# Two norms in halves, loads and GpSimd's splits reordered, last keys in half-precision parts: a four-layer kernel on eight cores

## The chip, the cores and the metric

One Trainium2 chip, eight of its cores. Each core takes 8 of the 64 sequences of 32 tokens, that is 256 tokens of 256 features, and runs the whole network on them; the cores exchange nothing, and each of them loads all the weights. The metric is the device time in microseconds of the slowest core; the median of three runs is given. A core has TensorE (PE), VectorE (DVE), ScalarE (ACT), GpSimd (POOL) and SyncE (SP), each with its own queue of instructions that run in order; they wait for one another through semaphores.

## The reference

Four layers with residuals, all in float32. Only what the change touches is shown whole.

```
# L0: transformer block with conditioning (16 heads of 128, MLP of 1024)
ada = cond @ ada_w + ada_b          # shift1, scale1, gate1, shift2, scale2, gate2
x1  = ln(x) * (1 + scale1) + shift1
q, k, v = split(x1 @ qkv_w + qkv_b)
y   = x + gate1 * (softmax(q k^T / sqrt(128)) v @ out_w + out_b)
y   = y + gate2 * (gelu((ln(y) * (1 + scale2) + shift2) @ w1 + b1) @ w2 + b2)
x   = x + y
# L1: GRU over 32 steps, state starts at cond
x   = x + states(x)
# L2: 8 blocks of 4 tokens, summed; keys of the blocks attend to one query
blk  = x.reshape(B, 8, 4, 256).sum(2);  keys = blk @ Wk.T
s    = (keys / rms(keys) * rms_w) @ query;  a = softmax(s)
proj = (sum_n a_n blk_n) @ Wo.T
x   = x + layernorm(x + proj) * gamma + beta
# L3: 32 Runge-Kutta steps of a coupled oscillator driven by x; tanh(q) @ coupling.T four times a step
x   = x + trace_of_q
```

## The kernel before

Activations lie with features on partitions (two chunks of 128, c or kc = 0 and 1) and tokens along the free axis; x_all is [128, 2, 256].

**Precision in parts.** A float32 product in L0 is made of three faster ones: each operand is split into a high part (ACT's Copy, or GpSimd's or DVE's) and a low part (what is left), and `three` (L410) issues high x high, low x high, high x low. The splits of weights are spread over engines: ACT makes W_hi, DVE makes the low part of chunk 0 (`weights_low`), GpSimd that of chunk 1 (L1573), and GpSimd alone splits out_w (wosp), ffn_w1 and ffn_w2 (fsp), w_ih (ihsp) and the coupling matrix (J_h, jsp). The recurrences use fp16 parts in the same way.

**Stages.** First norm 1. Then four units of four heads each: a unit projects q, k and v, makes the scores of its heads, and sums the output projection of the unit before it (`attend`, `head_sum`). PE runs this list in order, and within a unit the order is `project_qk(u, 0)`, for u of 2 and more `head_sum(u-2, 3)`, the eight conditioning products of that unit (`ada_tiles`), and then the other heads. The six vectors of ada are made two at the start (SCALE1, SHIFT1), one in each of units 1 to 3 (GATE1, SCALE2, SHIFT2: the table ADA_UNIT) and one after attention (GATE2). The first third of ada_w is loaded on its own; the other 1024 KB come as one transfer, for which PE waits in unit 1 (ld_ada2). Then residual, norm 2, the FFN, the GRU loop, the pooled layer and the Runge-Kutta loop.

**Loads.** All are issued by SP in a list: x, cond, the small vectors, the first part of ada_w, qkv_w of unit 0 in three parts, unit 1, out_w 0, unit 2, out_w 1, the rest of ada_w, four late matrices (w_hh, Wk, Wo, coupling), out_w 2, unit 3, out_w 3, the two halves of ffn_w1, ffn_w2, w_ih. SP waits ahead of a load whose place is still in use.

**A norm** (`norm`, `center`, `modulate`, `high`, `low`) is a chain over engines on 256 tokens at a time: PE sums over features with a matrix of 1/256 (`stat`), DVE subtracts the mean, ACT squares, PE sums again, ACT takes exp(-0.5 ln(var)), DVE multiplies and adds the conditioning, ACT copies the high part, DVE makes the low part. In norm 1 GpSimd does chunk 1 of the multiplications.

**Idle matmuls.** `keep_busy(n)` issues n matmuls on a zeroed tile. Their numbers are in IDLE (seven places) and FILL (norm 1).

**Between the loops.** After the last GRU step DVE finishes the last block sum, PE makes the keys of blocks 6 and 7 in f32 (`block_product`), ACT and DVE make the scores and the softmax, PE the projection of blocks 5 to 7, and DVE adds it to the centred rows (yt, in PARTS of 8 and 24 steps). ACT squares, PE sums the variances, ACT takes ln and exp (frs), DVE scales the first 8 rows and adds them to Dr, the drive of L3. ACT then loads the table for tanh and the Runge-Kutta loop begins.

Of the kernel before, what the change touches and what calls it, by code (L numbers as in the profile page):

```python
# [4 lines left out]
F32 = mybir.dt.float32  # L5
# [9 lines left out]
P = 128  # L15
# [68 lines left out]
IDLE = (25, 14, 16, 24, 18, 48, 16)  # L84
# [16 lines left out]
FILL = 9  # L101

# [34 lines left out]
LAST_STATE = gru_at(T - 1, "h1")  # L137


def build(nc, xT, small, cond, ada_w, qkv_w, out_w, ffn_w1, ffn_w2, w_ih, w_hh, wk, wo, coup, out):  # L140
# [16 lines left out]
    with ctx:  # L157
# [34 lines left out]
        assert r_end <= perm + 2 * slot + HU * D * 4  # L192

# [12 lines left out]
        (hp, gi_b, l_end) = row(  # L206
            l_end, ("hp", [P, 2, CB, 3], F16), ("gi_b", [P, 2, T, 2, CB], F16))
# [18 lines left out]
        VB, STAT, IDLE_BANK = (QB[0], KB[0]), SB, KB[1]  # L226
        UP = (0, 1, 2)
        ADA_BANK = {SCALE1: OB[1], SHIFT1: OB[0], GATE1: SB, SCALE2: SB, SHIFT2: SB, GATE2: OB[0]}
        ADA_UNIT = {1: GATE1, 2: SCALE2, 3: SHIFT2}
# [4 lines left out]
        LAST_KEY_BANK, SCORE_BANK, RMS_BANK, MEAN_BANK, VAR_BANK = 5, 6, 0, 1, (3, 2)  # L234
# [6 lines left out]
        def sem(name):  # L241
            return ctx.enter_context(nc.semaphore(name))

        ld_x, ld_small, ld_ada, ld_ada2, ld_ffn2, ld_ih, ld_late, stored = (sem(n) for n in (
            "ld_x", "ld_small", "ld_ada", "ld_ada2", "ld_ffn2", "ld_ih", "ld_late", "stored"))
# [11 lines left out]
        gru_pe, gru_act, gru_dve, gru_out, gru_set, blk_s, blk_p, split_s, id_s, gi_dn, gi_hi, gi_part, hh_dn, jsp, eye_s, bhn_s, wom_s, pp0, rk_set, idle_s, first_q, first_k, hh_hi, first_hi, first_v, mod_pool, gi_late, brz_s = (sem(n) for n in (  # L257
            "gru_pe", "gru_act", "gru_dve", "gru_out", "gru_set", "blk_s", "blk_p", "split_s", "id_s", "gi_dn", "gi_hi", "gi_part", "hh_dn", "jsp", "eye_s",
# [3 lines left out]
        l_pe, l_dve, l_act, l_prep, rk_pe, rk_act, rk_dve, rk_pool, drv, last_row, mean_pe, centred, keys_pe, keys_act, rest_rows, beta_s, first_rows, gi_left, in_first, brp_s = (sem(n) for n in (  # L262
            "l_pe", "l_dve", "l_act", "l_prep", "rk_pe", "rk_act", "rk_dve", "rk_pool", "drv", "last_row", "mean_pe", "centred", "keys_pe",
            "keys_act", "rest_rows", "beta_s", "first_rows", "gi_left", "in_first", "brp_s"))
# [6 lines left out]

        def ada_rows(which, c):

            return ada[:, 2 * which + c, :].unsqueeze(2).to_broadcast([P, B, T])

# [78 lines left out]
        def _(sp):  # L354
# [1393 lines left out]
```

## Time and profile before

| | us |
|---|---|
| median of three runs | 310.26 (309.45 to 311.25) |
| the profiled execution | 309.13 |
| its span on the slowest core (core 1) | 307.4 |
| spans of the eight cores | 305.7 to 307.4 |
| attention, norm 1 included (to the last head sum) | about 89 |
| residual, norm 2, FFN | 89 to 110 |
| GRU loop | 112 to 168 |
| pooled layer | 168 to 181 |
| Runge-Kutta loop | 181 to 307 |

Busy over the whole span: PE 78%, DVE 73%, POOL 43%, ACT 38%. These are means over stages with different limits, so each stage is read by itself. The profile shows core 1. Its times are microseconds from the first instruction; a line such as L428 is a line of the kernel before, and where a helper issues the instruction it is the helper's line. "[5.30 <-DMA ada_sb<-ada_w]" behind an instruction says that its engine sat idle for 5.30 us ahead of it and that the end of this transfer released it.

### The profile page before, as it was taken

The numbers are of one execution on the slowest core, as the hardware profiler recorded it, in microseconds if no ns is written. First come the engines' busy times: TensorE is split into PE (matmuls) and PEld (weight loads), VectorE is DVE, ScalarE is ACT, GpSimd is POOL, SyncE is SP. The second block draws the span as 40 slices with busy tenths as digits, with TensorE's granted clock in tenths as the row PEclk, the third lists the DMA queues.
The fourth block names the chain that finished last, engine by engine and source line by source line (L and its number), as shares of the span: only waits on it lengthen the run. The fifth ranks groups of instructions, "written<-read, shape, count | busy, mean of one in ns | idle before, by whom it ended". The sixth has DMA issues, their size and how long they took to land.

```text
span 307.4 us, 11362 instructions; the slowest of 8 cores (305.7 to 307.4 us)
## 1 busy us (share of the span) xinstructions
PE 240.3 (78%) x4357; PEld 215.1 (70%) x4357; DVE 224.2 (73%) x1328; ACT 117.5 (38%) x540; POOL 133.6 (43%) x338
## 2 busy tenths in 40 slices
PE   7893999999999989988998866566666666666664
PEld 6983889898889978878987755455555555555553
DVE  3744367756655566655555469999999999999997
ACT  2662254434216545433335154432333333333331
POOL 3669479959502313232223016533333333333331
PEclk9798599999999995555555555555555555555555
DMA  6999982400000000000000000000000000000000
GB/s 133 305 310 308 337 293 84 158 3 2 0 2 0 2 3 3 2 4 3 2 4 4 0 0 3 3 3 11 3 3 3 11 3 3 3 11 3 3 3 11
DMA packets 5158, 15.72 MB, mean 51 GB/s; under 512 B 1008, under 2 KB 1392, under 8 KB 4976
## 3 DMA queue, kind: packets, MB, share of 16 engines
q1 hardware_dynamic: 5104, 15.00, 15.4%
q8 instruction: 34, 0.56, 0.7%
q14 instruction: 20, 0.16, 0.2%
HBM read 14.74 MB, written 0.26 MB: 49 GB/s over the span
## 4 chain that ended last, share of the span: by engine, by line
DVE 45%; PE 38%; DMA 6%; issue 5%; ACT 3%; POOL 1%; SPq 1%; DVEq 0%; ACTq 0%
PE ps L415 13%; PE ps L693 8%; DVE ps L1423 6%; DMA ada_sb<-ada_w 6%; DVE ps L1428 5%; DVE cubed L1437 4%; DVE th_h L1417 4%; DVE cubic L1433 4%; PE ps L703 2%; PE ps L710 2%; PE ps L507 2%; PE ps L661 2%; PE ps L428 2%; DVE s_p L1478 2%; DVE s_p L1466 2%
## 5 line engine op out<-in xcount | busy, mean ns | idle before, releaser
L811 PE MATMUL ps<-th_h,J_h 128*128 128x8 f16 x2048 | 77.7, 170 | 48.1 <-ACT th_h L1045 47.5
L811 PEld LDWEIGHTS ps<-th_h,J_h 128*128 128x128 f16 x2048 | 66.6, 105 | 59.4 <-ACT th_h L1045 58.3
L1045 ACT ACTIVATE th_h<-ps 128x16 f16<-128x16 f32 x127 | 23.4, 184 | 82.4 <-DVE ps L1423 82.3
L1437 DVE TENSOR_TENSOR_SCAN cubed<-cubic 128x64 f32<-128x64 f32 x128 | 36.3, 284 | 0.0
L693 PE MATMUL ps<-hp,hh_b 128*128 128x8 f16 x768 | 32.9, 170 | 1.6 <-DVE hp L1333 1.4
L1655 POOL TENSOR_TENSOR V__146<-Pp,Kt 128x64 f32<-128x64 f32 x32 | 10.2, 318 | 49.6 <-DVE Pp L1492 49.6
L693 PEld LDWEIGHTS ps<-hp,hh_b 128*128 128x128 f16 x768 | 27.7, 104 | 4.9 <-DVE hp L1333 1.8
L1423 DVE SCALAR_TENSOR_TENSOR ps<-ps,cubed 128x16 f32<-128x16 f32 x127 | 23.4, 185 | 1.1
L1625 POOL TENSOR_TENSOR xtb<-xtb,terms__116 128x16 f32<-128x16 f32 x32 | 7.3, 228 | 38.1 <-DVE terms__116 L1336 38.0
L1428 DVE SCALAR_TENSOR_TENSOR ps<-ps,cubed 128x16 f32<-128x16 f32 x127 | 23.5, 185 | 0.1
L1417 DVE TENSOR_TENSOR th_h<-ps,th_h 128x16 f16<-128x16 f32 x127 | 21.9, 172 | 1.0 <-ACT ps L1047 1.0
L1047 ACT ACTIVATE ps<-ps 128x16 f32<-128x16 f32 x127 | 21.4, 168 | 0.1
L1325 DVE TENSOR_TENSOR_SCAN ps<-chain,ps 128x48 f32<-128x48 f32 x32 | 8.4, 262 | 16.3 <-ACT chain L980 15.3
L1433 DVE SCALAR_TENSOR_TENSOR cubic<-ps,cubed 128x48 f32<-128x48 f32 x96 | 20.1, 209 | 0.0
L415 PE MATMUL ps<-x_hi,W_hi 128*128 128x256 f32 x60 | 19.2, 319 | 0.1
L415 PE MATMUL ps<-x_hi,W_lo 128*128 128x256 f32 x60 | 17.8, 297 | 0.0
L415 PE MATMUL ps<-x_lo,W_hi 128*128 128x256 f32 x60 | 17.7, 295 | 0.0
L526 PE MATMUL ps<-idle 128*128 128x128 bf16 x205 | 15.4, 241 | 1.0 <-DVE idle L1057 1.0
L703 PE MATMUL ps<-hp,hh_b 128*128 128x8 f16 (+1 forms) x256 | 15.9, 180 | 0.0
L1101 DVE TENSOR_SCALAR qk<-ps,vec 128x256 f32<-128x256 f32 x16 | 7.7, 483 | 11.0 <-PE ps L415 10.1
L980 ACT ACTIVATE chain<-ps 128x16 f32<-128x16 f32 x32 | 6.2, 193 | 24.9 <-PE ps L693 24.7
L870 ACT ACTIVATE qk<-ps,vec 128x256 f32<-128x256 f32 x16 | 7.6, 474 | 20.7 <-PE ps L415 19.8
(238 smaller groups left out, 686.4 us busy)
## 6 DMA issues: line engine op xcount, KB each, us to landing
raw<-qkv_w SPq DMA_DIRECT2D x6, 768.0 KB, 11.3
raw_wo<-out_w SPq DMA_DIRECT2D x4, 512.0 KB, 10.8
raw<-qkv_w SPq DMA_DIRECT2D x3, 512.0 KB, 8.1
ada_sb<-ada_w SPq DMA_DIRECT2D x1, 1024.0 KB, 13.1
f_raw<-ffn_w SPq DMA_DIRECT2D x2, 512.0 KB, 8.9
f_raw<-ffn_w SPq DMA_DIRECT2D x1, 1024.0 KB, 6.0
hh<-w_hh SPq DMA_DIRECT2D x1, 768.0 KB, 13.7
ih_raw<-w_ih SPq DMA_DIRECT2D x1, 768.0 KB, 4.8
```

Source lines behind the costliest of these rows:

```text
L415: r = pe.matmul(out_, lhsT, rhs, start=first and i == 0, stop=last and i == n - 1, skip_group_check=skip)
L526: pe.matmul(ps[:, IDLE_BANK, 0:P], idle[:, :], idle[:, :], start=True, stop=True)
L693: r = pe.matmul(gate_sum(gate, t)[:, c, :], hh_b[:, w_, k, ms], hp[:, part, k * B:k * B + B, 2], start=False, stop=part == 1 and k == KC - ...
L703: r = pe.matmul(state_sums(t)[:, 0:n, c * B:c * B + B], hh_b[:, w_, k, ms], hp[:, 0:n, k * B:k * B + B, 2], start=False, stop=w_ == 0 and ...
L811: return pe.matmul(to[:, c * B:c * B + B], J_h[:, w_, kk, c * P:c * P + P], th_h[:, k % 2, part, kk * B:kk * B + B], start=first, stop=las ...
L1045: act.activation(th_h[:, k % 2, 0, :], before, ACT.Tanh).then_inc(rk_act, 1)
L1047: act.activation(th_ps, point, ACT.Tanh).then_inc(rk_act, 1)
L1417: inc(TT(th_h[:, k % 2, 1, :], th_ps if t or k > 1 else th[:, :], th_h[:, k % 2, 0, :], Su))
L1423: inc(STT(before, high_part, scale, wz, M, Ad))
L1428: inc(STT(point, couplings(k), scale, wz, M, Ad))
L1433: inc(STT(places(k + 1), couplings(k).unsqueeze(2).to_broadcast(shape), scale, wz.unsqueeze(2).to_broadcast(shape), M, Ad))
L1437: inc(dve.tensor_tensor_scan(flat(cubed[:, :, :]), factors(k), addends(k), 0.0, M, Ad))
```

## The change

Seven edits, made together.

1. **Loads.** The first part of ada_w (512 KB) is issued from ACT's queue at the start, ahead of ACT's table load. The rest comes in two pieces, GATE1 (256 KB) and the other three vectors (768 KB), with unit 3's weights between them; out_w 2 goes before the four late matrices.
2. **Conditioning products.** GATE1 is made in unit 2, SCALE2 in unit 3, SHIFT2 after attention; none in unit 1.
3. **GpSimd's order.** In unit 2 the coupling split (J_h) and the ffn_w1 splits are no longer ahead of or behind the weight splits; they come in unit 3, and the ffn_w2 split after unit 3's out_w split.
4. **Norms in halves.** Every step of both norms is issued for tokens 0 to 127 and 128 to 255 on its own, and so is the residual addition ahead of norm 2. The two halves use two regions of banks (`mean(i)`, `variance(i)`).
5. **Idle matmuls.** IDLE goes from (25, 14, 16, 24, 18, 48, 16) to (25, 2, 16, 6, 2, 22, 16).
6. **Last keys in fp16 parts.** GpSimd splits Wk and wo_c into fp16 parts (wk_p, wo_p), and the sums of blocks 5, 6 and the known three quarters of block 7 (bh). PE multiplies what is known first, then the last state's parts hp, which DVE now makes in the last step too, and projects right behind the keys. 24 small fp16 matmuls for the known parts and 24 for the last state replace 8 f32 products.
7. **Drive.** The pooled row addition, the squares and the sums of the 24 late rows are split by feature chunk, the two chunks' squares are added on DVE, and PE sums them in one product; the second exponential moves into the first Runge-Kutta step; only the first row of the drive is made ahead of the loop, the other seven in it.

```diff
-IDLE = (25, 14, 16, 24, 18, 48, 16)
+IDLE = (25, 2, 16, 6, 2, 22, 16)
...
-        ADA_UNIT = {1: GATE1, 2: SCALE2, 3: SHIFT2}
+        ADA_UNIT = {2: GATE1, 3: SCALE2}
...
-            sp.dma_start(ada_sb[:, :, 0:first], ada_w[:, :, 0:first]).then_inc(ld_ada, 16)
...
-            sp.dma_start(ada_sb[:, :, first:], ada_w[:, :, first:]).then_inc(ld_ada2, 16)
+            for own in (slice(2 * P * GATE1, 2 * P * GATE1 + 2 * P), slice(2 * P * SHIFT2, 12 * P)):
+                sp.dma_start(ada_sb[:, :, own], ada_w[:, :, own]).then_inc(ld_ada2 if own.start == 2 * P * GATE1 else ld_ada3, 16)
+                if own.start == 2 * P * GATE1:
+                    load_unit(3)
+            load_wo(2)
             for dst, src in ((hh, w_hh), (wk_sb, wk), (wo_sb, wo), (cp, coup)):
                 sp.dma_start(dst[:, :, :], src).then_inc(ld_late, 16)
-            load_wo(2)
-            load_unit(3)
             load_wo(3)
...
-            stat([x_all[:, c, :] for c in range(KC)], ps[:, STAT, 0:TOK]).then_inc(ln_pe, 1)
+            for i in range(2):
+                stat([x_all[:, c, half(i)] for c in range(KC)], mean(i)).then_inc(ln_pe, 1)
             keep_busy(IDLE[1])
-            pe.wait_ge(sqd, KC)
-            stat([sq[:, c, :] for c in range(KC)], ps[:, STAT, TOK:2 * TOK]).then_inc(ln_pe, 1)
+            for i in range(2):
+                pe.wait_ge(sqd, KC * (i + 1))
+                stat([sq[:, c, half(i)] for c in range(KC)], variance(i)).then_inc(ln_pe, 1)
...
-                if u:
+                if u in ADA_UNIT:
                     pe.wait_ge(soft, at(u - 1, SOFT, "sub"))
-                    if u == 1:
-                        pe.wait_ge(ld_ada2, 16)
+                    pe.wait_ge(ld_ada2 if u == 2 else ld_ada3, 16)
                     ada_tiles(ADA_UNIT[u])
...
-            pe.wait_ge(blk_s, 1)
-            for i in range(KC * KC):
-                r = block_product(last_key_ps, wk_sb, i, KEY_BLOCKS, NBLK)
-            r.then_inc(l_pe, 1)
+            pe.wait_ge(bh_s, 6)
+            pe.wait_ge(wp_s, 4)
+            known_part(*last_blocks[0])
+            pe.wait_ge(keys_act, 2)
+            known_part(*last_blocks[1])
+            pe.wait_ge(gru_dve, gru_at(T - 1, "h1"))
+            last_state(last_key_ps, wk_p, 1, 0)
+            last_state(last_key_ps, wk_p, 0, 0)
+            pe.wait_ge(gru_dve, gru_at(T - 1, "h2"))
+            last_state(last_key_ps, wk_p, 0, 1).then_inc(l_pe, 1)
+            last_state(proj_ps, wo_p, 1, 0)
+            last_state(proj_ps, wo_p, 0, 0)
+            last_state(proj_ps, wo_p, 0, 1).then_inc(l_pe, 1)
...
+            first = ADA_FIRST * P
+            act.dma_start(ada_sb[:, :, 0:first], ada_w[:, :, 0:first]).then_inc(ld_ada, 16)
...
+            log(0)
+            root(0)
+            log(1)
             act.preload_act_table_set(EXP_TANH)
...
+                    if (t, k) == (0, 2):
+                        root(1)
...
+            for i in range(2):
+                for c in range(KC):
+                    dve.wait_ge(gated, c + 1)
+                    TT(x_all[:, c, half(i)], x_all[:, c, half(i)], sq[:, c, half(i)], Ad).then_inc(gated, 1)
+            ada_add(SHIFT2)
+            center(2)
...
+            step(TT(yt[:, early, :, :], yt[:, early, :, :], awo[:, :, :].unsqueeze(1).to_broadcast([P, ROWS, KC, B]), Ad))
+            for c in range(KC):
+                step(TT(yt[:, late, c, :], yt[:, late, c, :], awo[:, c, :].unsqueeze(1).to_broadcast([P, n_late, B]), Ad))
+            rk_start()
+
+            dve.wait_ge(l_dve, 16)
+            TT(yt2[:, late, 1, :], yt[:, late, 1, :], yt[:, late, 1, :], M).then_inc(sq_s, 1)
+            dve.wait_ge(l_act, 6)
+            dve.wait_ge(sq_s, 1)
+            step(TT(yt2[:, late, 0, :], yt2[:, late, 0, :], yt2[:, late, 1, :], Ad))
...
+            drive(slice(0, 1), 18)
...
+                if t == 0:
+                    drive(slice(1, ROWS), 19)
...
-                if u == 2:
-
-                    pool.wait_ge(ld_late, 64)
-                    TS(J_h[:, 0, :, :], cp[:, :, :], 1.0, None, M).then_inc(jsp, 1)
...
-                if u == 2:
+                if u == NU - 1:
+                    pool.wait_ge(ld_late, 64)
+                    TS(J_h[:, 0, :, :], cp[:, :, :], 1.0, None, M).then_inc(jsp, 1)
                     pool.wait_ge(jsp, 1)
...
+            pool.wait_ge(wosp, NU)
+            for i, (into, src) in enumerate(((wk_p, wk_sb), (wo_p, wo_c))):
+                if i:
+                    pool.wait_ge(l_prep, 5)
+                TS(into[:, 0, :, :], src[:, :, :], 1.0, None, M).then_inc(wp_s, 1)
+                pool.wait_ge(wp_s, 2 * i + 1)
+                TT(into[:, 1, :, :], src[:, :, :], into[:, 0, :, :], Su).then_inc(wp_s, 1)
```

## Rows read from the trace of the kernel before

**Rows 1.** Stages: length, busy us by engine, granted clock, DMA share, GB/s
```profile
18.00:36.00 18.00, 12.63 (x112) 10.83 (x111) 6.08 (x14) 7.12 (x15) 11.78 (x9) 0.78 1.00 318
...
190.00:307.40 117.40, 71.53 (x1892) 61.29 (x1892) 114.12 (x919) 36.80 (x240) 45.78 (x178) 0.50 0.02 5
```

**Rows 2.** Timeline of PE, the conditioning products of units 1, 2, 3: start, us
```profile
31.46 1.85 PE L428 MATMUL ps<-cnd,ada_sb 128*128 128x8 f32 x8 [5.30 <-DMA ada_sb<-ada_w]
...
50.72 0.95 PE L428 MATMUL ps<-cnd,ada_sb 128*128 128x8 f32 x8
...
66.83 0.96 PE L428 MATMUL ps<-cnd,ada_sb 128*128 128x8 f32 x8
```

**Rows 3.** The same on core 7, unit 1
```profile
30.87 1.72 PE L428 MATMUL ps<-cnd,ada_sb 128*128 128x8 f32 x8 [4.24 <-DMA ada_sb<-ada_w]
```

**Rows 4.** Half a microsecond of unit 1, columns as in rows 1
```profile
33.50:34.00 0.50, 0.50 (x4) 0.50 (x4) 0.20 (x2) 0.00 (x0) 0.00 (x0) 0.50 1.24 352
```

**Rows 5.** The chain that ended last: first projection after L428, units 1 and 2
```profile
33.31 2.76 PE ps L415 x12
...
51.67 1.53 PE ps L415 x12
```

**Rows 6.** Timeline of norm 1
```profile
3.87 1.49 POOL L1533 TENSOR_SCALAR xo<-x_all 128x512 f32<-128x512 f32 x1 [3.37 <-DMA x_all<-xT]
...
8.56 0.42 DVE L1072 TENSOR_TENSOR xc<-xc,rs 128x256 f32<-128x256 f32 x1 [2.67 <-ACT rs L840]
...
10.33 0.63 ACT L895 ACTIVATE W_hi<-raw 128x512 fp32r<-128x512 f32 x1 [1.80 <-DMA raw<-qkv_w]
```

**Rows 7.** Timeline of residual, norm 2 and the FFN's start
```profile
89.93 0.75 DVE L1230 TENSOR_TENSOR x_all<-x_all,sq 128x256 f32<-128x256 f32 x2
...
94.94 2.84 PE L526 MATMUL ps<-idle 128*128 128x128 bf16 x48
95.28 0.76 DVE L1072 TENSOR_TENSOR xc<-xc,rs 128x256 f32<-128x256 f32 x2 [1.61 <-ACT rs L840]
...
97.68 0.38 PE L415 MATMUL ps<-x_hi,f_hi 128*128 128x256 f32 x1
```

**Rows 8.** Timeline of the last GRU step and the pooled layer
```profile
167.00 0.46 PE L693 MATMUL ps<-hp,hh_b 128*128 128x8 f16 x12
...
167.17 0.22 POOL L1623 TENSOR_TENSOR blk_part<-blk_part,xtb 128x16 f32<-128x16 f32 x1
...
168.66 1.89 PE L710 MATMUL ps<-blk,wk_sb 128*128 128x16 f32 x8 [1.20 <-DVE blk L1354]
...
174.71 0.29 DVE L1380 TENSOR_TENSOR s_bp<-ps,s_at 128x128 f32<-128x128 f32 x1 [0.47 <-PE ps L710]
...
175.88 0.29 DVE L1391 TENSOR_TENSOR yt<-yt,awo 128x128 f32<-128x128 f32 x1
176.09 0.28 DVE L1311 TENSOR_TENSOR yt<-xtb,ps 128x128 f32<-128x128 f32 x1
...
176.41 0.56 DVE L1391 TENSOR_TENSOR yt<-yt,awo 128x384 f32<-128x384 f32 x1
...
176.57 2.65 PE L802 MATMUL ps<-yt,ones 128*128 128x64 f32 x8 [0.98 <-ACT yt L1017]
...
180.10 1.28 ACT L1023 ACT_TABLE_LOAD   x1
```

**Rows 9.** Timeline of POOL, units 1 and 2, and ahead of the GRU loop
```profile
29.46 2.48 POOL L1522 TENSOR_TENSOR wo_lo<-raw_wo,wo_hi 128x512 fp32r<-128x512 f32 x2
36.10 1.49 POOL L1570 TENSOR_SCALAR J_h<-cp 128x512 f16<-128x512 f32 x1 [4.16 <-DMA cp<-coup]
37.56 4.21 POOL L1573 TENSOR_TENSOR W_lo<-raw,W_hi 128x512 fp32r<-128x512 f32 x3
...
112.11 1.09 POOL L1614 TENSOR_TENSOR xtb<-ysc,xo 128x176 f32<-128x176 f32 x2 [9.06 <-DVE ysc L1274]
```

**Rows 10.** One microsecond of the start, columns as in rows 1
```profile
4.00:5.00 1.00, 1.00 (x6) 0.80 (x7) 0.00 (x0) 0.00 (x0) 1.00 (x1) 1.00 0.81 80
```

More of the change, by code:

```diff
@@ L798, in _ @@
             r.then_inc(l_pe, 1)
-            for i, rows in enumerate(PARTS):
-                pe.wait_ge(l_act, 5 + i)
-                for c in range(KC):
-                    r = pe.matmul(variances(i), ones[:, :], yt2[:, rows, c, :], start=c == 0, stop=c == KC - 1)
-                r.then_inc(l_pe, 1)
+            pe.wait_ge(l_act, 5)
+            for c in range(KC):
+                r = pe.matmul(variances(0), ones[:, :], yt2[:, PARTS[0], c, :], start=c == 0, stop=c == KC - 1)
+            r.then_inc(l_pe, 1)
+            pe.wait_ge(l_dve, 17)
+            pe.matmul(variances(1), ones[:, :], yt2[:, PARTS[1], 0, :], start=True, stop=True).then_inc(l_pe, 1)
             pe.wait_ge(jsp, 2)
@@ L1296, in _ @@
             scaled_ffn(early)
-            dve.wait_ge(gated, 6)
+            dve.wait_ge(gated, 8)
             for c in range(KC):
@@ L1389, in _ @@
-            dve.wait_ge(l_dve, 12)
-            def pooled(rows):
-                step(TT(yt[:, rows, :, :], yt[:, rows, :, :], awo[:, :, :].unsqueeze(1).to_broadcast([P, rows.stop - rows.start, KC, B]), Ad))
-            pooled(PARTS[0])
-            dve.wait_ge(l_pe, 5)
-            step(centre(T - ROWS, ps[:, MEAN_BANK, 0:ROWS * B]))
-            dve.wait_ge(l_dve, 14)
-            pooled(PARTS[1])
-            dve.wait_ge(l_act, 8)
-            for c in range(KC):
-                r = STT(yt2[:, 0:ROWS, c, :], yt[:, 0:ROWS, c, :], gb[:, c:c + 1], frs[:, 0:ROWS, :], M, M)
@@ L1402, in _ @@
-            step(r)
-            dve.wait_ge(l_prep, 9)
-            dve.wait_ge(l_dve, 16)
-            TT(Dr[:, 0:ROWS, :, :], Dr[:, 0:ROWS, :, :], yt2[:, 0:ROWS, :, :], Ad).then_inc(drv, 1)
+            dve.wait_ge(l_dve, 13)
+            early, late = PARTS
+            n_late = late.stop - late.start
+            step(TT(yt[:, early, :, :], yt[:, early, :, :], awo[:, :, :].unsqueeze(1).to_broadcast([P, ROWS, KC, B]), Ad))
+            for c in range(KC):
+                step(TT(yt[:, late, c, :], yt[:, late, c, :], awo[:, c, :].unsqueeze(1).to_broadcast([P, n_late, B]), Ad))
@@ new lines, in _, with drive @@
+            rk_start()
[4 more added lines that the diff above has]
+            step(TT(yt2[:, late, 0, :], yt2[:, late, 0, :], yt2[:, late, 1, :], Ad))
+            def drive(rows, n):
+                for c in range(KC):
+                    r = STT(yt2[:, rows, c, :], yt[:, rows, c, :], gb[:, c:c + 1], frs[:, rows, :], M, M)
+                step(r)
+                dve.wait_ge(l_dve, n)
+                TT(Dr[:, rows, :, :], Dr[:, rows, :, :], yt2[:, rows, :, :], Ad).then_inc(drv, 1)
```

299 lines of the change are left out of this document (175 added, 124 removed).

## The prediction, made before the changed kernel ran

> **What bounds the kernel now.** I began with the busy time by stage [rows 1]. From 190 us on DVE is busy for 114.12 of 117.40 us: a time loop with no slack, whose body from its second step on the diff leaves alone. The gated loop before it is a chain of short steps that it also leaves alone, but for the last one. So the change can gain only before those loops (attention, the norms) and between them. In the stretch 18 to 36 us DMA is busy all the time at 318 GB/s and PE only 12.63 of 18.00 us: there PE waits for a load. The PE timeline names it [rows 2]: the eight conditioning products (L428) of unit 1 start at 31.46 after 5.30 us of idling for ada_w; core 7 idles only 4.24 us [rows 3]. That the pause costs more than itself is read from the granted clock: it is 0.50, the lower of the two levels (1.2 instead of 2.4 GHz), two microseconds after work has resumed [rows 4], and the same twelve projection matmuls take 2.76 us in unit 1 and 1.53 us in unit 2 [rows 5]. The other two regions are short chains of one instruction per engine, where each engine waits for the last: the norms [rows 6, 7] and the pooled stage between the loops [rows 8].
>
> **Part 1: ada_w in pieces, its products in units 2 and 3.** Unit 1 no longer waits for it. What goes: 5.30 us of idling; the eight products themselves in unit 1 (0.95 us, at the duration they have in unit 2); and the slow restart. From L428 of unit 1 to that of unit 2 PE takes 50.72 - 31.46 = 19.26 us, from there to the one of unit 3 66.83 - 50.72 = 16.11 us, with equal work in both; so the lower clock costs 3.15 us. Sum 9.40 us on core 1. Other cores idle up to 1 us less, and the slowest core sets the time: I take **9.1**. Upper bound 9.4; lower bound 5.3, the pause alone, if unit 1 finds other waits.
>
> What is late next? Unit 1 needs nothing new. Unit 2 needs its weights and their low parts by its start: 16.11 us less the L428 products and the head sum that open a unit, so some 14 us after 26.2, about 40. POOL makes half of the low parts [rows 9]: its output-weight splits end at 31.94, then it idled 4.16 us for the coupling matrix and only at 37.56 began 4.21 us of low parts. The change takes the coupling split (1.49 us) and that wait from in front of them, so they end near 36.2, four ahead of PE. Unit 3's weights move ahead of most of ada_w and of 1.5 MB of later weights: one 768 KB piece more stands before their end than stood before ada_w's landing near 31.4, 2.5 us at 318 GB/s, so 33.9, before unit 2 starts. SP waits at their place for unit 1's splits, which end near 26, while 768 KB issued earlier (output weights and the second ada piece) still move: the queue does not run dry. POOL then waits for unit 0's last head sum (about 41) before it can split the third output weights, and behind that stand unit 3's low parts: 3.6 and 4.3 us, done near 50, six before PE's unit 3 at about 56. The FFN's and input splits fall behind those; the same work with less idling between ends no later than before, when PE did not wait for it. All this costs nothing while these covers hold; where the smallest of them (four) is overrun, unit 2 waits the difference.
>
> **Part 2: norm 1.** The first ada_w piece goes to ACT's queue and starts about 1.4 us earlier, beside x. For: between 4 and 5 us the DMA engines are 0.81 busy but move 80 GB/s [rows 10], a hole that earlier transfers fill, and the first weights, which ACT awaited until 10.33 [rows 6], come sooner. Against: x (landed by 3.87) now shares the engines. If ada's 512 KB went fully before its end, x would come 524 KB / 318 GB/s = 1.6 us later; if not at all, 0. I take the middle, 0.8, as both start together. In halves rs comes about 2.9 us after x (the schedule of part 3) instead of 4.7 (8.56 less 3.87), so x_lo and DVE's four weight splits move by about 1 us; POOL's three operations become six of half the size, and the weight splits may still wait for data. Take **0.5**; bounds -0.8 (x late, and the halves gain nothing) and +1.3.
>
> The Trainium skill bears on this placement (DMA: Bandwidth & Descriptors, section Issuing engines are not separate DMA queues): transfers started by different engines run on the same 16 DMA engines and interleave, and a second issuer saves only issuing time. By that alone x pays the 1.6 us whole, and norm 1 gives -0.3 instead of 0.5; the hole in [rows 10] is why I do not take it so.
>
> **Part 3: norm 2 in halves.** Before: residual add on DVE from 89.93, mean, centre, square, variance, logarithm, exponential, then the rs multiplication at 95.28 and the first FFN matmul at 97.68 [rows 7]. DVE handles 256 elements in 0.38 us (0.76 for two); operations of 128 elements start 0.21 us apart [rows 8] (175.88 and 176.09). So a half is ready after two starts and one duration, 0.5, instead of 0.75 us; a pair of PE's statistics products I take as half, 0.6. First half: add ready 90.43, mean 91.1, centre 91.7, square 92.05, variance 92.7, root 93.45; second half 0.65 later. DVE starts at 93.45 instead of 95.28, 1.83 sooner, then has twelve half operations (12 x 0.21 = 2.5 us) where 2.40 passed before: 1.7 net, **1.5** taken. Bounds 0 (fixed costs eat it) and 1.9. PE's idle matmuls drop from 24, 18 and 48 to 6, 2 and 22; the 48 took 2.84 us and would end after x_lo in the new order, 22 end near 95.5, before it (96.1). The SHIFT2 products (0.95 us) stand where idle matmuls stood.
>
> **Part 4: last keys in fp16 parts, and the drive.** Before: eight f32 passes take 1.89 us from 168.66; the projection's eight stand after the scores and hold DVE until 174.71 [rows 8]. Now 24 matmuls on known parts run first. They wait for POOL's split of the last block: three dependent operations of 0.22 us from 167.17 with a hand-over after each, done near 168.05; DVE's half-precision state comes at the same time. Twelve fp16 matmuls took 0.46 us [rows 8] (at 167.00): 24 near 0.8, the next twelve 0.46, so keys near 169.3 instead of 170.55, **1.2** gained. Score work then ends 1.2 earlier, and DVE no longer waits for the projection behind it: 173.3 instead of 174.71, another 0.2. From there to the loop: the first addition at 174.5, the two late halves until 175.3, a square and a sum on DVE (0.36 each, between the 0.29 us of 128 and the 0.56 us of 384 elements) until 176.2, and of the variances' eight passes (2.65 us from 176.57) only two long ones remain at the end, 0.8: 177.1 instead of 179.22. The logarithm ends at 177.6; the second exponential moves into the loop behind ACT's table load (1.28 us, from 180.10 before), so the first tanh comes at 178.9 instead of 181.4. So **2.5** for the part; bounds 1.2 (only the keys) and 3.0. The drive of seven more rows lands on DVE while it waits for that tanh; of its 0.6 us about 0.1 shows.
>
> POOL's four fp16 splits of wk and wo_c stand ahead of its addition at 112.11, on which the gated loop's later inputs hang; before that POOL idled 9.06 us [rows 9]. Four operations of 512 elements at 1.6 at most (1.49 for the coupling's) are 6.4: hidden; uncovered, they would cost up to that.
>
> **Sum.** 9.1 + 0.5 + 1.5 + 2.5 = 13.6 us. The profiled execution took 309.13 us (span 307.4): 295.5. The median of the runs before, 310.26, is 1.1 above it, so **296.5** is my median.
>
> **Rivals.**
> *The halves give nothing.* An operation on half the tokens costs more than half, and more semaphores pass. For: 0.21 against 0.38 us. Against: the norms are hand-overs, not throughput. Both norms 0: 298.5. Chance 0.13.
> *The pause comes back elsewhere.* POOL or a load is late in units 1 to 3; POOL is the candidate, with its margin of four. Only the pause's 5.3 us is kept, 3.8 less: 300.3. Chance 0.12.
> *The clock falls early.* In norm 1 x is later and fourteen idle matmuls shrink to two, so PE pauses more and unit 0 starts at the lower level. The restart in [rows 5] cost 3.15 us, and norm 1 goes to its lower bound, 1.3 less: 301. Norm 2 with fewer idle matmuls is the same mechanism at the FFN, at a like price. Against: there real work now fills part of the gaps. Chance 0.10.
> *Slower.* The lower level holds through units 0 to 3, because PE, fed late by POOL, pauses in each. PE work at half speed takes twice its time, so it decides from 13.6 us of such work, most of a unit; over two units (32 us) the time is 296.5 + 32 = 329. Against: units 2 and 3 keep 16.11 us with POOL as loaded. Chance 0.03.
>
> **Numbers.** The forecast, 294 to 298, has 0.60. The range 294 to 300.5 takes in the first two rivals as well, 0.85 together, and leaves out the clock's two. A change under 0.5% (1.6 us) could hardly be told from none: it would need mishaps that sum to 12 us, the remaining 0.02; slower 0.03; faster 0.95.
>
> **What would show it.** Right: L428 in units 2, 3 and after attention with no idling before it, that of unit 2 near 41; granted clock 1.00 through attention; first FFN matmul about 6.2 us after the residual add (7.75 before); keys ready about 1.2 us sooner after the last state; the loop's first tanh another 1.3 sooner. Wrong: PE idling over 1 us in units 1 to 3 for POOL's low parts or a load; x landing after 5.5 us; a granted clock of 0.50 in unit 0 or the FFN; POOL's late addition setting the gated loop's pace.

## The result and the profile after

The changed kernel takes 300.09 us (median of four runs, 299.93 to 300.24); beside it the kernel before took 310.29. The ratio is 0.967, with a 95% interval of 0.9642 to 0.9699: faster by 3.3%. The forecast was 296.5, the range 294 to 300.5; the time lies at the range's upper end. The profiled execution took 299.93 us with a span of 298.1 on core 6, the slowest; the other seven cores have 294.9 to 296.2. So of the 13.6 us of the sum, 9.3 came on the slowest core (307.4 less 298.1); the spans of the other seven fell by 9.9 to 12.2 each. Core 6 alone is 2 us behind the rest in this execution; in the other three, two or three cores lie 1 to 3 us behind.

Where they came and went, each stage read from the same instruction in both traces (core 1 before, core 6 after), in us:

| stage | before | after | gain | predicted |
|---|---|---|---|---|
| start to unit 0's first projection | 13.41 | 15.98 | -2.57 | +0.5 |
| from there to unit 2's conditioning products | 37.31 | 27.61 | +9.70 | +9.1 |
| to the residual add | 39.21 | 40.03 | -0.82 | 0 |
| to the first FFN matmul | 7.75 | 6.28 | +1.47 | +1.5 |
| to the first scaled FFN output | 12.01 | 12.30 | -0.29 | 0 |
| to the last state of the gated loop | 58.28 | 58.70 | -0.42 | 0 |
| to the second loop's first tanh | 13.42 | 10.83 | +2.59 | +2.5 |
| to the end | 126.01 | 126.37 | -0.36 | 0 to -0.1 |
| sum | | | 9.30 | 13.6 |

Three rows are near the forecast; one has the wrong sign, and of four small losses only one was priced, at up to 0.1. I read PE's timeline of core 6 first (start, duration, in brackets the idle time ahead and what ended it).

```profile
5.94 1.50 PE L441 MATMUL ps<-sq,ones 128*128 128x128 f32 x8
9.15 3.21 PE L447 MATMUL ps<-cnd,ada_sb 128*128 128x8 f32 x16 [1.71 <-DMA vec<-small]
12.22 4.00 PE L545 MATMUL ps<-idle 128*128 128x128 bf16 x36
15.98 0.68 PE L477 MATMUL ps<-x_hi,W_hi 128*128 128x256 f32 x2
...
43.59 0.96 PE L447 MATMUL ps<-cnd,ada_sb 128*128 128x8 f32 x8
...
59.70 0.96 PE L447 MATMUL ps<-cnd,ada_sb 128*128 128x8 f32 x8
...
82.56 0.96 PE L447 MATMUL ps<-cnd,ada_sb 128*128 128x8 f32 x8
```

The last three lines answer to [rows 2]: no bracket, so no idling ahead of the conditioning products in units 2 and 3 and after attention; the pause is gone and does not come back. On the other seven cores unit 2's products start at 40.27 to 41.58, close to the 41 that I had named. The first four are the loss: sixteen products at 9.15 that waited for the small vectors, and then took 3.21 us (1.92 in the kernel before on the same core). The same core in stretches, columns as in [rows 1]:

```profile
8.50:9.00 0.50, 0.00 (x0) 0.00 (x0) 0.02 (x1) 0.00 (x0) 0.33 (x1) 1.00 0.98 310
...
9.50:10.00 0.50, 0.50 (x5) 0.50 (x4) 0.00 (x0) 0.00 (x0) 0.00 (x0) 0.59 0.78 201
10.00:10.50 0.50, 0.50 (x4) 0.50 (x4) 0.00 (x0) 0.21 (x1) 0.00 (x0) 0.50 0.91 344
...
17.00:90.00 73.00, 69.65 (x755) 62.70 (x753) 47.58 (x117) 33.62 (x74) 53.73 (x42) 1.00 0.48 149
18.00:36.00 18.00, 17.76 (x222) 15.60 (x221) 12.02 (x25) 11.75 (x24) 16.06 (x13) 1.00 0.79 233
```

From 18 to 36 us PE is now busy for 17.76 us and the granted clock is 1.00, against 12.63 and 0.78 [rows 1]; from 17 to 90 us it is 1.00, where [rows 4] showed 0.50. Ahead of that it falls: PE idles at 8.5, the granted clock is 0.59 and then 0.50 (1.2 GHz) at 10, when work has resumed, as it did behind the pause that the change removed. The DMA issues of the first 13 us on that core say what was late (size, then us from issue to landing; x and ada_w are issued at 0.79, the condition at 1.23, the small vectors at 1.70):

```profile
ada_sb<-ada_w ACTq DMA_DIRECT2D x1, 512.0 KB, 8.0
...
x_all<-xT SPq DMA_DIRECT2D x1, 256.0 KB, 2.8
vec<-small SPq DMA_DIRECT2D x1, 47.0 KB, 7.4
cnd<-cond SPq DMA_DIRECT2D x1, 8.0 KB, 5.7
```

In the kernel before, where ada_w is issued behind them at 2.16, the small vectors took 2.8 us on its slowest core:

```profile
vec<-small SPq DMA_DIRECT2D x1, 47.0 KB, 2.8
cnd<-cond SPq DMA_DIRECT2D x1, 8.0 KB, 2.5
```

x did not pay for ada_w's earlier start; the transfers that I had not named did. Over all eight cores the small vectors took 4.9 to 7.4 us (2.5 to 3.7 before), x 2.7 to 3.1 (2.7 to 3.0). The other stages that I had costed, first norm 2 and the FFN's start (timelines of DVE and PE), for [rows 7]:

```profile
83.62 0.89 DVE L1303 TENSOR_TENSOR x_all<-x_all,sq 128x128 f32<-128x128 f32 x4
...
87.34 0.49 DVE L1139 TENSOR_TENSOR xc<-xc,rs 128x128 f32<-128x128 f32 x2 [0.69 <-issue]
...
87.60 1.39 PE L545 MATMUL ps<-idle 128*128 128x128 bf16 x22
89.90 0.38 PE L434 MATMUL ps<-x_hi,f_hi 128*128 128x256 f32 x1 [0.92 <-DVE x_lo L1145]
```

DVE multiplies by rs 3.72 us after the residual add, where it took 5.35; the first FFN matmul follows 6.28 after it. Then the end of the gated loop and the pooled layer, for [rows 8]:

```profile
160.92 0.49 PE L807 MATMUL ps<-bh,wk_p 128*128 128x16 f16 x12 [0.62 <-POOL bh L1718]
161.26 0.47 PE L807 MATMUL ps<-bh,wo_p 128*128 128x24 f16 x12
161.58 0.46 PE L815 MATMUL ps<-hp,wk_p 128*128 128x8 f16 x12
...
162.08 0.19 DVE L1444 COPY keys<-ps 128x32 f32<-128x32 f32 x1 [0.77 <-PE ps L815]
...
166.05 0.29 DVE L1462 TENSOR_TENSOR s_bp<-ps,s_at 128x128 f32<-128x128 f32 x1
...
170.43 1.28 ACT L1088 ACT_TABLE_LOAD   x1
171.73 0.18 ACT L1110 ACTIVATE th_h<-ps 128x16 f16<-128x16 f32 x1
```

The keys are read 1.18 us after the start of the last state's scan (2.62 before), the pooled product starts 5.15 after it (6.74), the first tanh 10.83 (13.42). The eight f32 passes are gone; the 24 on known parts wait for GpSimd until 160.92, and PE turns to the last state's at 161.58, 0.26 us after DVE has finished its second part (161.32).

Two of the small losses have two rows each in the timelines of POOL and DVE (core 6): at the end of attention and at the end of the FFN.

```profile
77.09 2.23 POOL L1612 TENSOR_TENSOR ih_lo<-ih_raw,ih_hi 128x512 f16<-128x512 f32 x2
77.20 1.60 DVE L1224 TENSOR_TENSOR hh_b<-hh,hh_b 128x512 f16<-128x512 f32 x1
...
99.87 1.17 POOL L1705 TENSOR_TENSOR wo_p<-wo_c,wo_p 128x512 f16<-128x512 f32 x1
...
100.61 0.71 DVE L1330 TENSOR_TENSOR g_lo<-gel,g_hi 128x256 fp32r<-128x256 f32 x1 [0.99 <-ACT g_hi L1002]
...
104.61 1.10 POOL L1711 TENSOR_TENSOR xtb<-ysc,xo 128x176 f32<-128x176 f32 x2 [3.57 <-DVE ysc L1354]
```

In the kernel before the first two rows stood apart, and the FFN's last low part had no split beside it:

```profile
79.62 1.79 POOL L1522 TENSOR_TENSOR ih_lo<-ih_raw,ih_hi 128x512 f16<-128x512 f32 x2
...
84.25 0.68 DVE L1158 TENSOR_TENSOR hh_b<-hh,hh_b 128x512 f16<-128x512 f32 x1
...
108.39 0.43 DVE L1250 TENSOR_TENSOR g_lo<-gel,g_hi 128x256 fp32r<-128x256 f32 x1 [0.99 <-ACT g_hi L945]
```

GpSimd's input split ended at 81.41 then and ends at 79.32 now, two microseconds sooner; but attention came forward by six to seven, so DVE's low part of hh, at 84.25 before, now falls inside it. It takes 1.60 us instead of 0.68, and the attention outputs queued behind it on DVE wait. The last low part of the FFN (0.71 us, 0.43 otherwise) overlaps the last fp16 split in the same way. The late addition itself still waits for the FFN, after 3.57 us of idling where [rows 9] had 9.06.

A third loss shows at the start of the second loop. Behind the first tanh (171.73) DVE now makes the drive's seven rows, and only then the product that the loop waits for (core 6; in the second fence core 1 of the kernel before, whose first tanh is at 181.39):

```profile
171.53 0.46 DVE L1487 SCALAR_TENSOR_TENSOR yt<-yt,gb,frs 128x56 f32<-128x56 f32 x2
...
172.25 0.16 DVE L1506 TENSOR_TENSOR th_h<-ps,th_h 128x16 f16<-128x16 f32 x1
```

```profile
181.68 0.18 DVE L1417 TENSOR_TENSOR th_h<-ps,th_h 128x16 f16<-128x16 f32 x1 [1.02 <-ACT ps L1047]
```

The product starts 0.52 us after the tanh instead of 0.29, and the first step of that loop takes 4.11 us from tanh to tanh instead of 3.86.

### The profile page after: what moved, and what is told of

It reads as the page before. It is cut to its first block, busy times and chain, and to the rows that moved or that the text cites. A ratio compares the mean times of both kernels' runs of the same rounds, so it can differ in the third digit from the quotient of the medians.

```text
span 298.1 us, 11366 instructions; the slowest of 8 cores (294.9 to 298.1 us)
## 1 busy us (share of the span) xinstructions
PE 233.4 (78%) x4331; PEld 208.9 (70%) x4331; DVE 226.5 (76%) x1354; ACT 119.3 (40%) x552; POOL 140.9 (47%) x351
## 4 chain that ended last, share of the span: by engine, by line
DVE 47%; PE 40%; issue 5%; ACT 3%; DMA 2%; POOL 1%; SPq 0%; DVEq 0%; POOLq 0%; ACTq 0%
PE ps L434 16%; PE ps L716 8%; DVE ps L1512 7%; DVE ps L1517 5%; DVE cubed L1526 5%; DVE th_h L1506 4%; DVE cubic L1522 4%; DMA vec<-small 2%; PE ps L726 2%; PE ps L526 2%; PE ps L684 2%; DVE s_p L1568 2%; DVE BD L1205 2%; PE ps L447 2%; DVE s_p L1556 2%
## 5 line engine op out<-in xcount | busy, mean ns | idle before, releaser
L434 PE MATMUL ps<-x_hi,W_hi 128*128 128x256 f32 x60 | 18.0, 301 | 0.1
L434 PE MATMUL ps<-x_hi,W_lo 128*128 128x256 f32 x60 | 16.9, 282 | 0.0
L434 PE MATMUL ps<-x_lo,W_hi 128*128 128x256 f32 x60 | 16.9, 282 | 0.0
L1793 POOL TENSOR_TENSOR mm__150<-cubic 128x16 f32<-128x16 f32 x32 | 7.9, 246 | 14.7 <-DVE cubic L1549 14.7
L1770 POOL TENSOR_TENSOR U__139<-Dr,V__149 128x48 f32<-128x48 f32 x32 | 9.1, 286 | 11.2 <-DVE Dr L1490 8.7
## 6 DMA issues: line engine op xcount, KB each, us to landing
f_raw<-ffn_w SPq DMA_DIRECT2D x1, 1024.0 KB, 13.6
```

The lines of the kernel that those rows point to most:

```text
L434: r = pe.matmul(out_, lhsT, rhs, start=first and i == 0, stop=last and i == n - 1, skip_group_check=skip)
```

## The experiments

All comparisons below give the ratio to the kernel before on the same chip, with a 95% interval. The code shows the main lines of each edit, without its semaphores. "Slowest first projection" is the latest of the eight cores; "at the lower clock" counts cores on which the 36 idle matmuls ahead of it take over 3 us in one piece (2.2 to 2.8 otherwise). The kernel before has four such cores (slowest first projection 13.90), the changed one three.

My theory after the result was that the small vectors, late behind ada_w, cause norm 1's loss, the clock's fall included. The rival was that the two idle matmuls which stand where fourteen stood are too few.

**The first ada piece back behind the small vectors.**

```
- act.dma_start(ada_sb[:, :, 0:first], ada_w[:, :, 0:first])
  sp.dma_start(vec[:, :], small)
+ sp.dma_start(ada_sb[:, :, 0:first], ada_w[:, :, 0:first])
```

> The first ada piece goes back to SP's queue, behind the small vectors; all else as changed. Theory (the 2 to 3 us lost in norm 1 on the slowest core are the 47 KB of small vectors, which land late because ada's 512 KB now move beside them): no core waits for the small vectors any more, PE waits for ada_w instead as before the change (products at 8.0 to 8.8), the first projection starts at 13.9 at the latest (15.98 on core 6 with the change), and the time falls by about 2, to 298. Rival (the halves with their fewer idle matmuls let the granted clock fall, whatever the loads do): some core still has its sixteen ada products over 3 us and its first projection after 15; time 300.

299.33 us, ratio 0.9676 (0.9659 to 0.9693): no better than the changed kernel's 0.967. The loads did what the theory says: no core waits for the small vectors, the products start between 7.2 and 8.75. But five cores are at the lower clock, one of them after a wait of only 0.28 us, and the slowest first projection is at 15.67. PE on core 4:

```profile
8.73 3.33 PE L448 MATMUL ps<-cnd,ada_sb 128*128 128x8 f32 x16 [1.25 <-DMA ada_sb<-ada_w]
11.91 4.00 PE L546 MATMUL ps<-idle 128*128 128x128 bf16 x36
15.67 0.55 PE L478 MATMUL ps<-x_hi,W_hi 128*128 128x256 f32 x2
```

Theory wrong in what matters, rival right: with the old order of loads, norm 1's slowest core is still 1.8 us later than in the kernel before.

**The small vectors issued by ACT ahead of ada_w.**

```
- sp.dma_start(cnd ...); sp.dma_start(vec ...)
+ act.dma_start(cnd ...); act.dma_start(vec ...)
  act.dma_start(ada_sb[:, :, 0:first], ada_w[:, :, 0:first])
```

> The conditioning input and the small vectors are issued by ACT ahead of the first ada piece, which stays on ACT's queue; x stands alone on SP's queue ahead of the weights. Theory: the small vectors land before 7 us on every core, the ada products start at about 7.4 with no wait, the first projection at 11.5 to 12.3 on every core, and the slowest core gains about 3.7: 296.5 (295.5 to 297.5). Rival (the transfers share the same engines, so whatever is not first is late: x or ada_w takes the place of the small vectors): x lands after 5 us or the products wait for ada_w, the first projection stays at 13 to 16 on some core, time 299 to 300.

302.81 us, ratio 0.9791 (0.9774 to 0.9809): slower than the changed kernel by 1.2%, the opposite of the theory. The small vectors land 3.0 us after issue, but ada_w, issued at 1.71 behind them, lands 9.1 us later, beside the first weights, which SP issues from 1.23 on. PE on core 3:

```profile
10.98 3.55 PE L445 MATMUL ps<-cnd,ada_sb 128*128 128x8 f32 x16 [3.34 <-DMA ada_sb<-ada_w]
14.38 4.00 PE L543 MATMUL ps<-idle 128*128 128x128 bf16 x36
```

All eight cores wait and all are at the lower clock, first projections at 16.85 to 18.14. What is issued behind is late; the rival stated for this run holds.

**Fourteen idle matmuls again in norm 1.**

```
- IDLE = (25, 2, 16, 6, 2, 22, 16)
+ IDLE = (25, 14, 16, 6, 2, 22, 16)
```

> The idle matmuls between the mean and the variance of norm 1 go back from 2 to 14; the loads stay as changed. Theory (the wait for the small vectors comes first, and the clock falls in that wait): the wait remains on the same kind of core and the time stays within 0.5 us of the changed kernel's, 300; the clock of the first projection may still be low on the core that waits longest. Rival (too few idle matmuls): ada products take under 2 us on every core, the first projection starts before 14.5 everywhere, time 297 to 298.5.

297.83 us, ratio 0.9635 (0.9616 to 0.9653). No core at the lower clock, slowest first projection 12.24; slowest span 295.7. Core 2 waits for the small vectors as before, and keeps its clock:

```profile
8.16 1.95 PE L447 MATMUL ps<-cnd,ada_sb 128*128 128x8 f32 x16 [0.96 <-DMA vec<-small]
9.97 2.30 PE L545 MATMUL ps<-idle 128*128 128x128 bf16 x36
12.24 0.51 PE L477 MATMUL ps<-x_hi,W_hi 128*128 128x256 f32 x2
```

The rival's numbers, not the theory's. It is a matter of chance core by core, so I counted: with two idle matmuls and these loads (the changed kernel, and again below) seven of sixteen cores are at the lower clock, two of them without any wait for a load; with fourteen, in this kernel and the five below with the same loads in norm 1, three of 48, and those three had waited 0.48, 1.08 and 2.16 us. All executions of these runs together say much the same: the mean granted clock is 0.672 or less on 16 of 72 cores with two, on none of 192 with fourteen. Fourteen alone are no guarantee: the kernel before has them, and four of its eight cores are at the lower clock, one without a wait for a load; the next run has the same norm 1 and none of eight. Why these two differ isn't shown.

**Part 1 alone on the kernel before.** ada_w in pieces, its products in units 2, 3 and after attention, the loads behind the first weights and GpSimd's splits in the new order; the first ada piece, the norms and the last keys as before.

```
- ADA_UNIT = {1: GATE1, 2: SCALE2, 3: SHIFT2}
+ ADA_UNIT = {2: GATE1, 3: SCALE2}
...
```

> The kernel before with part 1 alone: ada_w in pieces with its products in units 2, 3 and after attention, the loads reordered behind the first weights, GpSimd's splits in the new order; norms, last keys, drive and the first ada piece's queue as before. The prediction's price of part 1 was 9.1: 310.3 - 9.1 = 301.2. Theory now: 9.4 to 9.7 are gained up to unit 2's products, and some 0.8 is given back at the end of attention, where DVE's low parts of hh meet GpSimd's input splits that now run later beside them (1.6 us instead of 0.7): 301.5. Rival (the pause was worth only its 5.3 us, and the rest of the changed kernel's gain comes from the other parts): 304 to 305.

301.02 us, ratio 0.9735 (0.972 to 0.975), 8.2 us less than before. Two rows of core 2, the slowest (PE, DVE):

```profile
41.36 0.96 PE L430 MATMUL ps<-cnd,ada_sb 128*128 128x8 f32 x8
...
74.99 1.58 DVE L1160 TENSOR_TENSOR hh_b<-hh,hh_b 128x512 f16<-128x512 f32 x1
```

Unit 2's products start at 41.44 at the latest of the eight cores, where it was 50.72: 9.28 us gained, against 9.1 predicted (about 1 of them ahead of unit 0; more on this behind the experiments). Then the low part of hh is held here too, so the loss at the end of attention belongs to part 1.

The next four are the kernel with fourteen idle matmuls (297.83) and one edit each.

**DVE's two low parts of hh behind the third and fourth attention output.**

```
- if h < 2:
-     state_weights_rest(h)
+ if h >= 2:
+     state_weights_rest(h - 2)
```

> The kernel with 14 idle matmuls, and DVE's two low parts of hh put behind the third and the fourth attention output instead of the first and the second. Theory (the first of them, two SBUF operands in, is held while GpSimd's input split runs; it took 1.60 us instead of 0.7 and delayed the outputs behind it): no hh_b operation over 0.8 us, unit 2's products to the residual add 39.2 instead of 40.0, and the time 0.8 less than with 14 idle matmuls alone (297.8), 297.0. Rival (DVE's outputs wait for ACT there anyway, or the delay moves to the new place, ahead of the residual add): no change, 297.8, or up to 0.7 more.

297.21 us, ratio 0.9608 (0.9592 to 0.9624). DVE on core 6:

```profile
78.25 0.68 DVE L1224 TENSOR_TENSOR hh_b<-hh,hh_b 128x512 f16<-128x512 f32 x1
...
79.41 0.68 DVE L1224 TENSOR_TENSOR hh_b<-hh,hh_b 128x512 f16<-128x512 f32 x1
```

Both at 0.68; GpSimd's split beside which they no longer stand takes 1.80 instead of 2.23, and the stage from unit 2's products to the residual add 39.33 instead of 40.03. As the theory says, 0.7.

**wk's splits ahead of the residual add.**

```
+ pool.wait_ge(wosp, NU)
+ TS(wk_p[:, 0, :, :], wk_sb[:, :, :], 1.0, None, M)
+ TT(wk_p[:, 1, :, :], wk_sb[:, :, :], wk_p[:, 0, :, :], Su)
  pool.wait_ge(gated, 6)
```

> The kernel with 14 idle matmuls, and GpSimd's two splits of wk put ahead of its wait for the residual add, in the 4 us in which it idled, so that only the two of wo stand behind the FFN's start. Theory (the last low part of the FFN met the last split, 0.71 instead of 0.43 us, and the FFN took 0.29 longer): the FFN comes back to 12.0, 0.3 less in all, 297.5. Rival (GpSimd's earlier splits now meet DVE's outputs and the residual add): 0.3 is gained and as much or more lost at the end of attention; 297.8 or more. A no-change is within what this measurement can tell; the stage's own time in the trace decides.

297.9 us, ratio 0.9626 (0.9609 to 0.9643): no change that the time can tell; one core's x landed late (first projection 13.76), which covers the rest. The stage tells it: the FFN takes 12.00 to 12.02 us on all eight cores, as before the change, with its last low part at 0.43 (12.30 and 0.71 in the changed kernel), and unit 2's products to the residual add stay at 40.04 to 40.07. So 0.29 is gained and nothing given back.

**GpSimd's block split one step later**, and **DVE's stream shifted.** These two ask why step 29 of the gated loop takes 2.05 us, where the others take 1.73. The row of DVE in the changed kernel, and a line of the DMA queues in the same microseconds (154 to 158):

```profile
156.68 0.26 DVE L1405 TENSOR_TENSOR_SCAN ps<-chain,ps 128x48 f32<-128x48 f32 x1 [0.91 <-PE ps L716]
```

```profile
q8 instruction: 1, 0.02, 2.1%
```

```
- if i == 0 and n > PROJ_BLOCKS:
+ if i == 1 and n > PROJ_BLOCKS:
```

> The kernel with 14 idle matmuls, and GpSimd's split of a finished block moved one step later (steps 25 and 29 instead of 24 and 28); DVE's and PE's instructions unchanged. With the change, step 29 of the gated loop takes 2.05 us where every other takes 1.73. Theory A (GpSimd's split at the end of step 28 holds DVE): the long step moves to 30 or disappears. Theory B (the stall belongs to a place in DVE's own instruction stream, beside a load of instructions that the trace shows at 156.2): step 29 stays at 2.05. The time moves by 0.3 at most in either.

```
- dve.memset(BD[:, :, :, :], 0.0)
+ for u in range(2):
+     for a in range(NT * HU):
+         dve.memset(BD[:, u, a, :], 0.0)
```

> The kernel with 14 idle matmuls, and the memset of BD at the start cut into 16 pieces, so that all later instructions of DVE stand 15 places further on in its stream; nothing else changes. Theory B (the long step 29 belongs to a place in DVE's stream): the 2.05 us step moves two or three steps forward, to 26 or 27, and the long steps 20 and 31 of the second loop move as well or vanish. Theory A (GpSimd's split): step 29 stays at 2.05. Time within 0.5 us of 297.8, unless the later end of the memset delays norm 1.

297.83 us for both (0.9626, 0.9611 to 0.9642; 0.9629, 0.9613 to 0.9645). With GpSimd's split moved, step 29 still takes 2.05, its scan after the same 0.91 of idling: theory A is out.

```profile
154.71 0.26 DVE L1405 TENSOR_TENSOR_SCAN ps<-chain,ps 128x48 f32<-128x48 f32 x1 [0.91 <-PE ps L716]
```

With fifteen more instructions ahead in DVE's stream no step of the loop is longer than in the kernel before but the last, by 0.1 (58.30 to 58.42 us to the last state, about 58.7 otherwise), and in the second loop the long steps 20 and 31 (4.00 and 4.06 us, 3.87 in most others) give way to 5, 12, 23 and 30. The kernel before has such steps too (2 and 4 of the second loop, 4.33 and 4.12 us). So the stall belongs to a place in DVE's stream, not to the work. That the step would move to 26 or 27 was wrong: it vanished, and the second loop took 0.3 more. The trace shows a load of instructions in the same tenths of a microsecond, which suggests the mechanism; that it was DVE's own isn't shown.

**The changed kernel again, and combinations.**

> The changed kernel once more, unaltered, beside the combinations. Theory (with 2 idle matmuls the granted clock falls in norm 1 on the cores that wait longest for the small vectors, which is chance core by core): again two or more of the eight cores have the first projection after 13, the slowest after 14; about 0.4 to 1 per cent slower than the combination of the three edits; 0.966 of the kernel before. Rival (the slow start of one core was chance of a single execution): no core after 13, 0.962.

299.55 us, ratio 0.9685 (0.9663 to 0.9707). Four cores at the lower clock, slowest first projection 15.17: the slow start was no accident of one execution.

The three edits together (the diffs above):

> The changed kernel with the three edits that gained singly: 14 idle matmuls in norm 1, DVE's low parts of hh two outputs later, wk's splits ahead of the residual add. If they add up: 0.7 and 0.3 less than with the idle matmuls alone (297.8): 296.8, 0.959 of the kernel before. If the earlier splits of wk meet the low parts of hh in their new place, DVE is held there again (1.6 us): 297.5 or more.

296.81 us, ratio 0.9596 (0.9577 to 0.9615). No core at the lower clock. From unit 2's products to the residual add 39.29 to 39.33 us, the FFN 11.99 to 12.02 on the eight cores: both gains are kept. The second low part of hh does meet wk's split (1.26 us at 78.96 on core 4), but nothing that attention needs stands behind it. By the stages, the edits add up.

The three edits, with the small vectors alone on ACT's queue and ada_w behind x on SP's:

```
- sp.dma_start(cnd ...); sp.dma_start(vec ...)
+ sp.dma_start(ada_sb[:, :, 0:first], ada_w[:, :, 0:first])
...
- act.dma_start(ada_sb[:, :, 0:first], ada_w[:, :, 0:first])
+ act.dma_start(cnd ...); act.dma_start(vec ...)
```

> The three edits, and the conditioning input and the small vectors on ACT's queue while the first ada piece goes behind x on SP's queue, so that neither stands behind the other's issue. If small descriptors land within 3.1 us of issue when the queue ahead of them is empty: no wait for the small vectors, ada products at 7.5 to 8 on every core, the slowest core's first projection 12.5, 296.3. If ada_w lands as late as when it stood behind the small vectors (8.5 or after) the products wait for it and the clock falls on some cores: 297 to 298.

296.25 us, ratio 0.9583 (0.9564 to 0.9601), the fastest of the study: 3.3 us under the changed kernel beside it. On core 4:

```profile
7.27 1.85 PE L446 MATMUL ps<-cnd,ada_sb 128*128 128x8 f32 x16
...
11.45 0.50 PE L476 MATMUL ps<-x_hi,W_hi 128*128 128x256 f32 x2
```

```profile
ada_sb<-ada_w SPq DMA_DIRECT2D x1, 512.0 KB, 4.9
...
vec<-small ACTq DMA_DIRECT2D x1, 47.0 KB, 2.7
```

One core of eight waits for a load (0.47 us), and all first projections lie between 11.12 and 11.92. Against the three edits alone the intervals overlap; the 0.9 us at the slowest first projection is what speaks for it.

Nine more idle matmuls ahead of the products, on the three edits:

```
+ keep_busy(FILL)
  pe.wait_ge(ld_small, 32)
  pe.wait_ge(ld_ada, 16)
```

> The three edits, and nine more idle matmuls between the variance and the ada products, so that PE works through more of the wait for the small vectors. If the clock on the waiting core is what is left of norm 1's loss: no core with ada products or idle matmuls at the lower clock, first projections between 11.5 and 12.8, 296.3. If the nine (0.6 us) only delay the products on the cores that wait for nothing: 0.3 to 0.5 slower than without them, 297.2.

297.1 us, ratio 0.9607 (0.9589 to 0.9625): not faster. Two cores fell to the lower clock all the same, after waits of 1.03 and 0.63 us. More filling doesn't replace an earlier load.

## Why the prediction was right and wrong

**Part 1 (9.1) had the mechanism right, and its size by luck to 0.2.** The pause, the slow restart and the products are what went. By itself the part gained 9.28 up to unit 2's products. But its three terms all lie behind unit 0's first projection, and that came at 12.40 on the core whose products were latest (core 4) where it was 13.41 on core 1 before, though norm 1 is the same in both. From there to unit 2's products the run took 29.04 us instead of 37.31: 8.3 gained, where the terms sum to 9.4 and I took 9.1. POOL's margin held, but it was thinner than the four that I gave it: its low parts for unit 2 ended at 37.9 on core 6, 3.5 us before PE's unit 2 at 41.42, and 2.1 to 2.4 us before it on the other cores. Those for unit 3 ended at 51.8, 5.7 before PE's unit 3 at 57.54 (six forecast).

The step that failed is the one that called the f2 and input splits harmless because the same work "ends no later than before, when PE did not wait for it". They do end sooner (79.32 against 81.41), but everything else on the path came forward by six, and it was DVE that met them, not PE: 0.82 lost, 0.7 of which the fifth experiment gave back by moving two DVE instructions. The Trainium skill (SBUF — State Buffer, section "SBUF: two separate sides") says that a DVE operation with two SBUF inputs and a GpSimd operation that reads SBUF lock each other out for a whole instruction. The traces agree: 1.60 us beside the split, 0.68 apart from it, and the attention outputs, with one input in PSUM, took 0.47 to 0.48 throughout.

**Part 2 (0.5) failed**: -2.15 on the slowest core (the 7.13 gained at unit 2's products less part 1's 9.28). I asked whether x would be late, and x landed at 3.59 to 3.98 us on the eight cores (3.52 to 3.87 before); the 0.8 that I took for it was not paid. I did not ask it of the small vectors, which the same PE wait needs. The sentence of the Trainium skill that I set against the hole in [rows 10] (DMA: Bandwidth & Descriptors, section "Issuing engines are not separate DMA queues": transfers interleave, whoever issues them) held in kind, since somebody paid: the small vectors, at 4.9 to 7.4 us to landing instead of 2.5 to 3.7. That x would pay 1.6 whole was my own conclusion, and did not come. The path was wrong as well. I timed norm 1 by rs, which was to come 2.9 us after x instead of 4.7; it came after 3.83 on core 6. And on the slow cores DVE waits behind it for the conditioning products, before the change too (0.63 us on core 1, 0.88 on core 7; 2.27 on core 6 after), so rs does not set the time there.

But the larger step is the other one: I named the fall from fourteen idle matmuls to two only in the rival on the clock, and gave it 0.10. The one reason that I set against it, that real work now fills part of the gaps, spoke of norm 2; for norm 1 I had none. The third experiment shows that two are too few. With the clock kept, unit 2's products come at 41.05 on the slowest core, so the halves and the early piece are worth 0.4 there; in two other kernels with the clock kept they come at 41.58 and 41.67, so even that is within the scatter.

**The rival that happened** is "the clock falls early": the clock fell on three cores of eight, and on the slowest, with the wait, it left the stage 2.65 us short of its forecast, where I had priced it at 4.45. My range was drawn to leave this rival out, at 301. That the time lies inside the range all the same is luck: the fall cost less than its price. That it lies so near 301 is chance too, since four further losses (1.9 us together) were in neither sum. (My sum gives 296.7; the 296.5 was rounded down.)

**Part 3 (1.5) was right**: 1.47, by way of 0.21 us between half operations and 22 idle matmuls that end before x_lo; the clock held at the FFN (1.00 from 86 to 102 us). **Part 4 (2.5) was right**: 1.44 at the keys where I had 1.2, and 2.59 to the first tanh.

**The terms set to nothing** were the rest. The FFN: -0.29; the splits were hidden under POOL's idle time, as I said, but not from DVE, whose last low part ran beside one of them. The gated loop: -0.42. Of this 0.32 is step 29, which the shift of DVE's stream removes, and 0.1 the last step, where DVE now makes the half-precision state ahead of the last scan (0.77 us from scan to scan, 0.68 before). The second loop: -0.36 against the 0.1 that I gave the drive. Its first two steps, with the seven rows, cost 0.25 and 0.06; step 2 is 0.22 shorter; step 20, and the stretch from step 31 to the end, are 0.13 longer each. For the two loops my reason was that the diff leaves their bodies alone. Their instructions it does, but for the first and the last step; their place in the stream it does not.

## What to carry over

When a change moves a stage forward, look not only at whether each off-path engine is still in time, but at which instructions now run beside each other: the loss sat on DVE, which waits for none of GpSimd's splits. When a transfer starts earlier, list what is now issued behind it, however small and on whatever queue: 47 KB issued 0.9 us later paid, the 256 KB issued with it did not. And treat filler matmuls as work with a price in clock: remove them one group at a time, and read the granted clock of all cores, as the slowest sets the time.

## What the runs showed of the hardware

- What is issued behind a large transfer is late, on another queue too. 47 KB took 4.9 to 7.4 us to land when issued 0.9 us after 512 KB on another queue, 2.5 to 3.7 with the 512 KB issued 0.5 us behind them, and 2.7 to 3.1 when both were issued within 0.01 us of each other on two queues (the run of 296.25 us). x, issued together with the 512 KB, stayed at 2.7 to 3.1.
- The granted clock falls after the idling that seems to cause it, in the midst of work: on core 6 PE is idle from 7.4 to 9.1, the clock is still 1.00 from 9 to 9.5, and 0.50 from 10 on. On two cores of the changed kernel run again the idle matmuls took 3.71 and 3.75 us with no wait for a load at all.
- An unrolled loop has stalls that belong to the instruction stream: 0.32 us in one step of 1.73, at the same step on every core read, gone when fifteen instructions were put in ahead. The Trainium skill (Runtime: NRT & Kernel Launch, section "Instruction fetch mechanics") says that each sequencer fetches its instructions in 16 KiB blocks by its own DMA queue and that the cost of a boundary is mostly hidden; the trace has packets of that size (34 on one queue, 0.56 MB), one of them in the long step. That the step's 0.32 us are such a fetch fits, but isn't shown.
